# A 3x3 convolution as 32-row products over resident rows, and single pooled rows per strip for the attention

## The chip, the cores and the metric

The kernel runs on the 8 cores of one Trainium2 chip. Each core computes one image of the batch by the same program, and no core waits for another. The metric is device time in microseconds (us), that of the slowest core.

## What is computed

Two layers on x of 8 x 32 channels x 512 x 512, all float32:

```
x = x + sigmoid(conv7x7([max_c(f), mean_c(f)]) + b) * f       # layer 0
    f = conv1x1([xb * gate, xb]) + conv_b,  xb = groupnorm(x)
    gate = sigmoid((max_2x2(xb) + mean_2x2(xb)) * mlp_w + 2 * mlp_b)
x = x + conv3x3(groupnorm(x)) + bias                          # layer 1
```

`groupnorm` has 16 groups of 2 channels over the whole image, so each layer needs the statistics of its whole input before it can begin. The 7x7 convolution goes from 2 planes (maximum and mean over channels) to 32 channels, the 3x3 one from 32 to 32. Below, y is layer 0's result.

## The kernel before

A tile is 8 image rows: 128 partitions are 4 strips (`SUB`) of 2 rows times 32 channels, and 1024 columns are a strip's 2 rows. There are 64 tiles (`TILES`) of 512 KB.

First pass: all x tiles are loaded, last tile first, into `xt`, a ring of 16 slots (`XRING`), and VectorE takes their statistics (L631). The last 16 loaded stay for the second pass.

Layer 0 runs in steps, and each engine's instructions stand in this order by step. TensorE: L500 and L518 (the 1x1 convolution, 128x128 weights), L510 (8 transposes of the tile before), L528 (transpose of pooled values), L541 (7x7 convolution of the tile seven steps back). VectorE: L669 to L688 (argument of the gate), L699 and L700 (maximum and sum over channels of the transposed tile), L708 (x times gate), L717 (f times the attention, seven to eight steps late). ScalarE: L403 (mixed out of PSUM), L412 (pooled values), L425 (gate), L434 (sigmoid of the attention), L439 (squares for the statistics). GpSimd: L321 and L333 (the sum that is y).

The pooled rows go through DRAM (`pooled_scratch`): SP, the sync engine's queue, stores them (L228, twice, as two copies in which consecutive row pairs follow each other in memory) and loads them back as taps for the 7x7 convolution: `im` has 126 partitions (9 rows x 2 planes x 7 shifts, `WIN7`), each 1032 long, one buffer for each half tile of 4 rows; L541 uses it twice, shifted by a row. Each product is 126x64: two output rows of 32 channels, and the other half tile goes to the other 64 columns of the array. `im` has three slots, so the taps of a tile wait for L541 of three tiles before. SP also stores y (L259), in an order in which the rows of a pair lie together, and loads x for the steps from 16 on (L266), all in one queue: per step pooled rows, y, x, taps.

Layer 1 (L567 to L578): for each tile, SP loads windows of y from DRAM (L281, `win`, 1024 KB: 128 partitions are 4 rows x 32 channels, and consecutive windows overlap by half). For each of two output-row pairs and each of three column shifts there is one 128x64 product to the lower and one to the upper 64 columns of the array, 12 in a tile, with 64 = two output rows x 32 channels. A row outside the three of an output row has zero weights. The identity (+ x) is added to the weights of the middle shift (`c3_f`). ScalarE evicts (L454) and stores the output (L464). The borders of the image are rows filled with the mean, `mrow`.

A float32 matmul stands in the trace as two records, called passes here; a "round" is the time in which products on disjoint parts of the array run once.

Of the kernel before, what the change touches and what calls it, by code (L numbers as in the profile page):

```python
# [15 lines left out]
ALU = mybir.AluOpType  # L16
ACT = mybir.ActivationFunctionType
# [3 lines left out]
P = 128  # L21
# [12 lines left out]
WIN7 = K7 + 2  # L34
TAPS = WIN7 * 2 * K7
TAPS_8 = (WIN7 - 1) * 2 * K7
SROW = W + K7 + 1
TWO_ROWS = SROW + W
# [3 lines left out]
PAIRS = ROWS // 2  # L42
W3 = W + 2
ROW_PAIRS = H // 2

XRING = 16
MRING = 10
IMRING = 3
WRING = 3
# [9 lines left out]
LEAD_X = 8  # L59
SP_POOLED = TILES - 4  # L60
# [3 lines left out]
CHUNKS = list(range(1, TILES)) + [0]  # L64
# [11 lines left out]
def build(nc, x, mlp_w, mlp_b, conv_wt, conv_b, att_wt, att_b, c3_wt, c3_b,  # L76
          ident_c, group_c, group_win_c, chscale_c, icentre_c, out):
    with ExitStack() as ctx:
# [12 lines left out]
        pooled_d = nc.dram_tensor("pooled_scratch", (SH, 2, 2, SROW), F32, kind="Internal").ap()  # L91

        y_d = nc.dram_tensor("y_scratch", ((ROW_PAIRS + 1) * C * 2, W), F32, kind="Internal").ap()
# [7 lines left out]
        ps_parx, ps_pary = ps[:, 7, 256:260], ps[:, 7, 260:264]  # L101
# [6 lines left out]
        def c3_bank(i, u):  # L108
            return ps[:, i % 2 * 2 + u, :]

# [3 lines left out]
        group_win = sb("group_win", [P, P])  # L114
        chscale = sb("chscale", [P, 1])
        icentre = sb("icentre", [P, 64])
        mix_w = sb("mix_w", [P, 2, P])
        mix_s = sb("mix_s", [P, 2, P])
        att_w = sb("att_w", [P, 64])
        att_s = sb("att_s", [P, 64])  # L120
        c3_w = sb("c3_w", [P, 3, 64])
        c3_s = sb("c3_s", [P, 3, 64])
        c3_f = sb("c3_f", [P, 64])
# [12 lines left out]
        win = sb("win", [P, WRING, PAIRS, W3])  # L136
# [4 lines left out]
        work = sb("work", [P, 3, N])  # L141
        prod = work[:, 0:2, :]
        ot = work[:, 0:WRING, :].rearrange("p s (u w) -> p s u w", u=2)
        stat = sb("stat", [P, 2, STATS])
        statT = sb("statT", [STATS, 3, P])
        im = sb("im", [P, IMRING, 2, TWO_ROWS])
# [23 lines left out]
        pad_rows = sem("pad_rows")  # L170
# [23 lines left out]
        win_in = sems("win_in", WRING)  # L194
        c3_done = sems("c3_done", 2)
        out_done = sems("out_done", 2)
        o_out = sems("o_out", WRING)


        def y_tile(k):  # L200

            return bass.AP(y_d.tensor, (k * SUB * C * 2 + 1) * W, [[2 * W, P], [2 * C * W - W, 2], [1, W]])

        def y_windows(k):
            return bass.AP(y_d.tensor, k * PAIRS * C * 2 * W, [[W, P], [2 * C * W, PAIRS], [1, W]])

        def y_border(last):
            at = (ROW_PAIRS * C * 2 + 1) * W if last else 0
            return bass.AP(y_d.tensor, at, [[2 * W, C], [1, W]])

        def pooled_rows(k, copy):

            row = k * ROWS + 3 - copy
            return bass.AP(pooled_d.tensor, (4 * row + copy) * SROW + 3, [[2 * SROW, 2 * ROWS], [1, W]])

        def taps(k, h):
            return bass.AP(pooled_d.tensor, (k * ROWS + 4 * h) * 4 * SROW,
                           [[2 * SROW, 2 * (WIN7 - 1)], [1, K7], [1, TWO_ROWS]])  # L220

        def last_taps(k, h):
            return bass.AP(pooled_d.tensor, (k * ROWS + 4 * h + WIN7 - 1) * 4 * SROW,
                           [[1, K7], [2 * SROW, 2], [1, TWO_ROWS]])

        def store_pooled(eng, n):
            for copy in range(2):
                eng.dma_start(pooled_rows(n, copy), statT[:, n % 3, :]).then_inc(pooled_out[n % 3], 16)  # L228
# [5 lines left out]
        def _(sp):  # L234
# [7 lines left out]
            def load_taps(n):  # L242
                slot = n % IMRING


                for tile in ([0, 1] if n == 0 else [min(n + 1, TILES - 1)]):
                    sp.wait_ge(pooled_out[tile % 3], 32 * (tile // 3 + 1))

                if n >= IMRING:
                    sp.wait_ge(att_done, n - IMRING + 1)  # L250
                for h in range(2):
                    sp.dma_start(im[0:TAPS_8, slot, h, :], taps(n, h)).then_inc(im_in[slot], 16)  # L252
                    sp.dma_start(im[TAPS_8:TAPS, slot, h, :], last_taps(n, h)).then_inc(im_in[slot], 16)  # L253

            def store_y(n):
                slot = n % XRING

                sp.wait_ge(y_done, n + 1)
                sp.dma_start(y_tile(n), xt[:, slot, :].rearrange("p (r w) -> p r w", r=2)).then_inc(y_out[slot], 16)  # L259
# [8 lines left out]
            def load_window(i):  # L268
                k, slot = CHUNKS[i], i % WRING


                if k:
                    for n in ([0, 1, 2] if i == 0 else [min(k + 1, TILES - 1)]):
                        sp.wait_ge(y_out[n % XRING], 16 * (n // XRING + 1))

                if k in (0, TILES - 1):
                    sp.wait_ge(pad_rows, 32)

                if i >= WRING:
                    sp.wait_ge(c3_done[1], i - WRING + 1)  # L280
                sp.dma_start(win[:, slot, :, 1:1 + W], y_windows(k)).then_inc(win_in[slot], 16)  # L281


            sp.wait_ge(zeroed, 16 * -(-4 * SH // P))
            for step in range(TILES):
                if step < SP_POOLED:

                    sp.wait_ge(statT_done, step + 1)
                    store_pooled(sp, step)
                if step < SP_POOLED and step >= LAG_STORE:  # L290
                    store_y(step - LAG_STORE)
                if XRING <= step + LEAD_X < TILES:
                    load_x(step + LEAD_X)

                if 0 <= step + LEAD_X - TILES < WRING:
                    load_window(step + LEAD_X - TILES)
                if step >= 2:
                    load_taps(step - 2)
            load_taps(TILES - 2)
            load_taps(TILES - 1)  # L300
            for n in range(SP_POOLED - LAG_STORE, TILES):
                store_y(n)


            for i in range(WRING, TILES):
                if i == WRING:

                    sp.wait_ge(y_ready, 1)
                    sp.dma_start(y_border(False), mrow[0:2 * C:2, :]).then_inc(pad_rows, 16)
                    sp.dma_start(y_border(True), mrow[0:2 * C:2, :]).then_inc(pad_rows, 16)  # L310
                load_window(i)
# [28 lines left out]
        def _(act):  # L340
            def root(which, par):
# [5 lines left out]
                (ident[:, :], ident_c), (group[:, :], group_c), (group_win[:, :], group_win_c),  # L347
                (chscale[:, :], chscale_c), (icentre[:, :], icentre_c),
# [5 lines left out]
            ]  # L354
            assert len(small_loads) == SMALL_LOADS
# [4 lines left out]
            act.wait_ge(zeros_set, 4)  # L360
            loads = []
            for s in range(SUB):
                for part in range(2):
# [3 lines left out]
            whole, below, row = K7 * 2 * K7, 2 * 2 * K7, 2 * K7  # L367
            loads.append((att_w[0:whole, 0:C], att_wt[:, :]))
            loads.append((att_w[below:TAPS_8, C:2 * C], att_wt[0:whole - row, :]))
            loads.append((att_w[TAPS_8:TAPS, C:2 * C],  # L370
                          att_wt[whole - row:whole, :].rearrange("(t d) c -> d t c", t=2)))
            for r in range(2):
                for dy in range(3):
                    row = r + dy
                    at = row // 2 * 64 + row % 2
                    loads.append((c3_w[at:min(at + 64, P):2, :, r * C:(r + 1) * C],
                                  c3_wt[dy].rearrange("d c o -> c d o")))
# [5 lines left out]
            rows = pooled_d.rearrange("h t n w -> (h t n) w")  # L383
            for at in range(0, 4 * SH, P):
                m = min(P, 4 * SH - at)
                act.dma_start(rows[at:at + m, :], zeros[0:m, :]).then_inc(zeroed, 16)
# [7 lines left out]
            for step in range(STEPS + 1):  # L394
# [10 lines left out]
                n = step - LAG_STAT - 1  # L405
                if 0 <= n < TILES:

                    act.wait_ge(st_done, n + 1)

                    if n >= 3:  # L410
                        act.wait_ge(pooled_out[n % 3], 32 * (n // 3))
                    act.activation(statT[:, n % 3, :], ps_st, ACT.Copy).then_inc(statT_done, 1)  # L412

                    if n >= SP_POOLED:
                        act.wait_ge(statT_done, n + 1)
                        store_pooled(act, n)
                n = step
                if n < TILES:
# [3 lines left out]
                    if n >= 1:  # L422
# [5 lines left out]
                                   bias=px[:, 7:8], scale=px[:, 6:7]).then_inc(gate_done, 1)  # L428
                n = step - LAG_SIG
# [16 lines left out]
            for i, k in enumerate(CHUNKS):  # L446
                slot = i % WRING

                if i >= WRING:
                    act.wait_ge(o_out[slot], 16 * (i // WRING))  # L450
                for u in range(2):

                    act.wait_ge(c3_done[u], i + 1)
                    act.activation(ot[:, slot, u, :], c3_bank(i, u), ACT.Identity, bias=py[:, 9:10])\  # L454
                        .then_inc(out_done[u], 1)

                    if i == TILES - 1:
# [350 lines left out]
```

## Time and profile before

| | us |
|---|---|
| three runs | 995.98, 1002.84, 1015.26 |
| median | 1002.84 |
| the profiled execution's own time | 1005.86 |
| its span on core 0, the slowest | 1003.7 |
| busy in it: PE, DVE, ACT, POOL | 790.6, 506.5, 360.8, 229.9 |
| spans of the eight cores | 979.0 to 1003.7 |

The profile shows one execution on its slowest core. PE is TensorE's matmuls, PEld its weight loads, DVE is VectorE, ACT is ScalarE, POOL is GpSimd; a name with q (SPq, ACTq) is that engine issuing a transfer. L576 is line 576 of the kernel. "[0.52 <-issue]" behind a row is idle time of the engine before it and what ended it. The groups of rows that the prediction rests on stand further below.

### The profile page before, as it was taken

The page shows a single profiled execution, that of the slowest core. Times are in us where ns is not written, and L with a number is a line of the kernel's source. Part 1 is how long each engine was busy: PE and PEld are TensorE (multiplying, and loading weights), DVE is VectorE, ACT ScalarE, POOL GpSimd, SP SyncE. Part 2 cuts the span into 40 slices and gives each one's busy share as a digit, 9 for nine tenths or more (in the row PEclk, how much of TensorE's full clock was granted, in tenths as well). Part 3 has the DMA queues.
Part 4 walks back from the last instruction along what each step waited for, and adds up shares of the span by engine and source line. Part 5 has one row for each costly group of instructions (what it writes and reads, how often), then busy time and mean ns, then how long its engine had stood idle before and what let it go on. Part 6 is the DMA issues. An engine that isn't in the chain of part 4 may idle for free.

```text
span 1003.7 us, 9883 instructions; the slowest of 8 cores (979.0 to 1003.7 us)
## 1 busy us (share of the span) xinstructions
PE 790.6 (79%) x3180; PEld 304.4 (30%) x3180; DVE 506.5 (50%) x746; ACT 360.8 (36%) x519; POOL 229.9 (23%) x132
## 2 busy tenths in 40 slices
PE   0000088998888778889898978599999999999998
PEld 0000034444333333334343333133333333333332
DVE  5588769998778877779787975320000000000000
ACT  0000123665445554446455544532222222222222
POOL 0000022454444444345444542510000000000000
PEclk9999999999989999989999998899999999999999
DMA  8999703799999999999999998968999999999997
GB/s 277 311 336 334 264 3 99 200 254 278 257 258 267 261 265 262 253 266 287 270 280 273 291 285 263 276 219 272 303 312 293 293 302 308 312 302 295 303 301 243
DMA packets 111177, 269.18 MB, mean 268 GB/s; under 512 B 12479, under 2 KB 21055, under 8 KB 111127
## 3 DMA queue, kind: packets, MB, share of 16 engines
q1 hardware_dynamic: 96096, 230.06, 79.7%
q10 hardware_dynamic: 15031, 38.50, 9.8%
q8 instruction: 26, 0.43, 0.2%
q14 instruction: 24, 0.20, 0.1%
HBM read 192.77 MB, written 75.74 MB: 268 GB/s over the span
## 4 chain that ended last, share of the span: by engine, by line
DMA 45%; PE 37%; SPq 11%; DVE 3%; issue 2%; ACT 2%; POOLq 0%; POOL 0%; ACTq 0%; DVEq 0%
PE ps L576 27%; DMA y_scratch<-xt 23%; DMA xt<-x_dram 9%; DMA win<-y_scratch 6%; DMA im<-pooled_scratch 4%; SPq L253 4%; SPq L252 3%; PE ps L500 3%; PE ps L518 3%; SPq L228 3%; PE ps L541 2%; DVE bnx L631 2%; DMA pooled_scratch<-statT 2%; PE ps L510 1%; SPq L240 1%
## 5 line engine op out<-in xcount | busy, mean ns | idle before, releaser
L576 PE MATMUL ps<-win,c_s 128*64 128x512 f32 x1024 | 241.3, 592 | 0.0
L333 POOL TENSOR_TENSOR xt<-xt,mixed 128x1024 f32<-128x1024 f32 x64 | 150.5, 2352 | 263.7 <-DVE hmax L688 236.3
L541 PE MATMUL ps<-im,att_s 126*64 126x512 f32 x512 | 142.1, 681 | 71.3 <-DMA im<-pooled_scratch 69.3
L454 ACT ACTIVATE work<-ps,py 128x512 f32<-128x512 f32 x128 | 87.9, 687 | 249.5 <-PE ps L576 249.5
L500 PE MATMUL ps<-xt,mix_s 128*128 128x512 f32 x256 | 134.4, 650 | 8.5 <-ACT mixed L403 8.5
L576 PE MATMUL ps<-win,c_f 128*64 128x512 f32 x512 | 132.2, 594 | 3.0 <-DMA win<-y_scratch 2.9
L403 ACT ACTIVATE mixed<-ps,px 128x1024 f32<-128x1024 f32 x64 | 71.3, 1113 | 166.2 <-PE ps L518 166.2
L717 DVE SCALAR_TENSOR_TENSOR mixed<-mixed,ps 128x1024 f32<-128x1024 f32 x64 | 78.0, 1219 | 92.1 <-ACT ps L434 92.0
L518 PE MATMUL ps<-work,mix_s 128*128 128x512 f32 x256 | 122.4, 601 | 0.9 <-DVE work L708 0.9
L321 POOL TENSOR_TENSOR vsum<-xt 128x512 f32<-128x512 f32 x64 | 81.5, 1273 | 164.6 <-DMA xt<-x_dram 115.1
L576 PEld LDWEIGHTS ps<-win,c_s 128*64 128x64 f32 x1024 | 73.0, 136 | 146.8 <-issue 146.8
L434 ACT ACTIVATE ps<-ps,attb 128x1024 f32<-128x1024 f32 x64 | 69.6, 1088 | 91.9 <-PE ps L541 90.8
L631 DVE BATCH_NORM_STATS2 bnx<-xt 128x6 f32<-128x512 f32 x128 | 82.0, 685 | 32.6 <-DMA xt<-x_dram 31.9
L484 PE MATMUL ps<-px,group 128*128 128x1 f32 x2 | 0.6, 348 | 120.7 <-DVEq L596 120.7
L708 DVE SCALAR_TENSOR_TENSOR work<-xt,px,ps 128x1024 f32<-128x1024 f32 x64 | 82.0, 1281 | 15.4 <-ACT ps L425 14.0
L541 PEld LDWEIGHTS ps<-im,att_s 126*64 126x64 f32 x512 | 33.7, 147 | 152.0 <-DMA im<-pooled_scratch 101.8
L699 DVE TENSOR_REDUCE stat<-ps 128x32 f32<-128x1024 f32 x64 | 78.0, 1218 | 2.4 <-PE ps L510 2.4
L700 DVE TENSOR_REDUCE stat<-ps 128x32 f32<-128x1024 f32 x64 | 77.8, 1215 | 0.0
L500 PEld LDWEIGHTS ps<-xt,mix_s 128*128 128x128 f32 x256 | 46.5, 202 | 100.3 <-issue 100.3
L439 ACT ACTIVATE mixed<-xt,px 128x1024 f32<-128x1024 f32 x64 | 73.0, 1140 | 3.6 <-POOL xt L333 3.5
L510 PEld LDWEIGHTS ps<-ident,mixed 128*128 128x128 f32 x512 | 60.0, 141 | 34.6 <-issue 33.8
L510 PE MATMUL ps<-ident,mixed 128*128 128x128 f32 x512 | 66.4, 273 | 0.0
(78 smaller groups left out, 349.1 us busy)
## 6 DMA issues: line engine op xcount, KB each, us to landing
win<-y_scratch SPq DMA_DIRECT2D x64, 1024.0 KB, 9.3
im<-pooled_scratch SPq DMA_DIRECT2D x128, 451.5 KB
xt<-x_dram SPq DMA_DIRECT2D x112, 512.0 KB, 15.7
y_scratch<-xt SPq DMA_DIRECT2D x64, 512.0 KB, 10.9
out_dram<-work ACTq DMA_DIRECT2D x63, 512.0 KB, 8.0
im<-pooled_scratch SPq DMA_DIRECT2D x128, 56.4 KB
pooled_scratch<-zeros ACTq DMA_DIRECT2D x16, 260.0 KB
pooled_scratch<-statT SPq DMA_DIRECT2D x120, 32.0 KB, 8.4
```

The source lines that it names most:

```text
L321: pool.tensor_tensor(vsum[:, n % 2, :], xt[:, slot, 0:W], xt[:, slot, W:N], ALU.add)\
L333: pool.tensor_tensor(xt[:, slot, :], xt[:, slot, :], mixed[:, n % MRING, :], ALU.add)\
L454: act.activation(ot[:, slot, u, :], c3_bank(i, u), ACT.Identity, bias=py[:, 9:10])\
L500: pe.matmul(ps_mix[:, r, :], mix_s[:, 1, :], xt[:, slot, r * W:(r + 1) * W], start=True, stop=False)
L510: last = pe.transpose(ps_tr[:, b // CH, b % CH * P:b % CH * P + P], mixed[:, n % MRING, b * P:(b + 1) * P], ident[:, :])
L518: last = pe.matmul(ps_mix[:, r, :], mix_s[:, 0, :], prod[:, n % 2, r * W:(r + 1) * W], start=False, stop=True)
L541: last = pe.matmul(att_banks(n)[64 * h:64 * h + 64, r, :], att_s[0:TAPS, :], im[0:TAPS, slot, h, r * SROW:r * SROW + W], start=True, stop= ...
L576: last = pe.matmul(bank[64 * g:64 * g + 64, :], w, win[:, slot, 2 * g + u, dx:dx + W], start=(at == 0), stop=(at == 2))
L631: last = dve.bn_stats(bnx[:, n, r, :], xt[:, slot, r * W:(r + 1) * W])
L699: dve.tensor_reduce(dst[:, 0], src, AX_X, ALU.max)
L708: dve.scalar_tensor_tensor(out=prod[:, new % 2, :].rearrange("p (r w) -> p r w", r=2), in0=xt[:, new % XRING, :].rearrange("p (r w) -> p r ...
L717: dve.scalar_tensor_tensor(out=mixed[:, n % MRING, :], in0=mixed[:, n % MRING, :], scalar=1.0, in1=att_banks(n).rearrange("p a n -> p (a n ...
```

## The change

**Taps.** `im` now holds, for each strip of 2 output rows, 8 rows x 2 planes x 7 shifts = 112 partitions of 512 columns; a tile has 4 such loads. The weights exist twice (`att_s[:, r, :]`, for the upper and lower of the two output rows), and each product is 112x32, with the four strips in the four 32-column parts of the array. One copy of the pooled rows is stored, by ScalarE, right behind `statT`; the gate stands ahead of `statT` in ScalarE's order.

**Resident y.** `xt` has 26 slots. The first 38 tiles (`STORED`) are stored as plain tiles and loaded back in layer 1; the other 26 stay. Stores of y and loads of x are issued in 4 of 5 steps (`paced`).

**Layer 1.** It reads `xt` itself, tiles two at a time in 32 phases, last tiles first. For each strip (32 partitions) there are "inside" products, 32x64: the strip's two rows to the strip's own two output rows, 2 rows x 3 shifts; and "across" products, 32x32: the lower row to the strip below, the upper row to the strip above, 3 shifts. The even tile of a phase writes the lower half of the array's columns, the odd tile (`h` = 1) the upper half. Nine turns make a phase: inside products 2 to 6, the first inside product of the next phase, three across; the odd tile is `LAG_ODD` = 3 turns behind. Banks alternate between two sets of 4. ScalarE evicts two banks of a phase, VectorE two, then VectorE adds a correction to the first and last column (`edges`), since shifted products now have 511 columns and no padding.

Core of the diff:

```diff
-XRING = 16
+XRING = 26
...
+PHASES = TILES // 2
+LAG_ODD = 3
+STORED = TILES - XRING
...
+LAG_LOAD = 10
+PACE = 5, 4
...
+def paced(first, n):
+
+    return first + n * PACE[0] // PACE[1]
...
+            def load_y(k):
+                slot = k % XRING
+
+                sp.wait_ge(y_out[slot], 16 * (k // XRING + 1))
+
+                held = k + XRING
+                if held % 2:
+                    sp.wait_ge(c3_done[0], PHASES - held // 2)
+                    sp.wait_ge(c3_done[1], PHASES - held // 2)
...
+            for f in range(PHASES):
+                slot, banks = f % OTRING, f % 2 * 4
+
+                if f >= OTRING:
+                    act.wait_ge(o_out[slot], 32 * (f // OTRING))
+                act.wait_ge(c3_done[0], f + 1)
+                act.wait_ge(c3_done[1], f + 1)
+                act.activation(ot[:, slot, 0:2, :], ps[:, banks:banks + 2, :], ACT.Identity, bias=py[:, 9:10])\
+                    .then_inc(out_act, 1)
...
-                        for h in range(2):
-                            last = pe.matmul(att_banks(n)[64 * h:64 * h + 64, r, :], att_s[0:TAPS, :],
-                                             im[0:TAPS, slot, h, r * SROW:r * SROW + W], start=True, stop=True)
+                        for s in range(SUB):
+                            last = pe.matmul(att_banks(n)[s * C:(s + 1) * C, r, :], att_s[0:TAPS, r, :],
+                                             im[0:TAPS, slot, s, :], start=True, stop=True)
...
+            def inside(h, f, i, strip):
...
+                if i == 0 and strip == 0:
+                    y_loaded(tile)
...
+                    if f >= 2:
+                        pe.wait_ge(out_act, f - 1)
+                        pe.wait_ge(out_dve, f - 1)
+                last = pe.matmul(ps[64 * h:64 * h + 64, banks + strip, to],
+                                 c3_in_s[lanes, row, dx, :, :].rearrange("p a c -> p (a c)"),
+                                 y_row(tile, row, lanes)[:, at], start=(i == 0), stop=False)
+                if i == 5 and strip == SUB - 1:
+                    last.then_inc(c3_half[h], 1)
...
+            def across(h, f, i, strip):
...
+                    pe.wait_ge(c3_half[h], f + 1)
...
+                pe.matmul(ps[64 * h:64 * h + C, banks + below, to], c3_next[lanes, 1, dx, :],
+                          y_row(tile - (strip == SUB - 1), 1, lanes)[:, at], start=False, stop=(dx == 2))
+                last = pe.matmul(ps[64 * h + C:64 * h + 64, banks + above, to], c3_next[lanes, 0, dx, :],
+                                 y_row(tile + (strip == 0), 0, lanes)[:, at], start=False, stop=(dx == 2))
...
+            for t in range(9 * PHASES + LAG_ODD):
+                for strip in range(SUB):
+                    turn(0, t, strip)
+                    turn(1, t - LAG_ODD, strip)
...
+                dve.tensor_scalar(ot[:, slot, 2:4, :], ps[:, banks + 2:banks + 4, :], py[:, 9:10], None, ALU.add)\
+                    .then_inc(out_dve, 1)
```

**How it moves instructions.** TensorE in layer 1, before; `c_f` and `c_s` are the convolution's weights, 64x512 is the shape of the result, and the rows are one tile:

```order
L576 MATMUL ps<-win,c_f 64x512 [waits out_done0,win_in1]
L576 MATMUL ps<-win,c_f 64x512
L576 MATMUL ps<-win,c_s 64x512 x4
L576 MATMUL ps<-win,c_f 64x512 [waits out_done1]
L576 MATMUL ps<-win,c_f 64x512
L576 MATMUL ps<-win,c_s 64x512 x4
```

And after (lines of the changed kernel), one of the rounds in which the even half works across (L583, L585) while the odd half works inside (L563):

```order
L583 MATMUL ps<-xt,c_next 32x512 [waits c3_half0]
L585 MATMUL ps<-xt,c_next 32x512
L563 MATMUL ps<-xt,c_in_s 64x511
L583 MATMUL ps<-xt,c_next 32x512
L585 MATMUL ps<-xt,c_next 32x512
L563 MATMUL ps<-xt,c_in_s 64x511
L583 MATMUL ps<-xt,c_next 32x512
L585 MATMUL ps<-xt,c_next 32x512
L563 MATMUL ps<-xt,c_in_s 64x511
L583 MATMUL ps<-xt,c_next 32x512
L585 MATMUL ps<-xt,c_next 32x512
L563 MATMUL ps<-xt,c_in_s 64x511
```

A round is now 12 products of two sizes, one strip after the other. SP's queue in the middle of layer 0, one step before:

```order
L228 DMA pooled_scratch<-statT 16x4x128 x2
L259 DMA y_scratch<-xt 128x2x512
L266 DMA xt<-x_dram 128x1024
L252 DMA im<-pooled_scratch 112x1x1032
L253 DMA im<-pooled_scratch 14x1x1032
L252 DMA im<-pooled_scratch 112x1x1032
L253 DMA im<-pooled_scratch 14x1x1032
```

And after, four steps and the beginning of a fifth:

```order
L260 DMA xt<-x_dram 128x1024
L253 DMA y_scratch<-xt 128x1024
L247 DMA im<-pooled_scratch 112x1x512 x4
L260 DMA xt<-x_dram 128x1024
L247 DMA im<-pooled_scratch 112x1x512 x4
L260 DMA xt<-x_dram 128x1024
L253 DMA y_scratch<-xt 128x1024
L247 DMA im<-pooled_scratch 112x1x512 x4
L260 DMA xt<-x_dram 128x1024
L253 DMA y_scratch<-xt 128x1024
L247 DMA im<-pooled_scratch 112x1x512 x4
L253 DMA y_scratch<-xt 128x1024
```

The pooled stores have left SP's queue, and x and y are missing in one step of five. They stand now in ScalarE's order, of which this is one step after:

```order
L380 ACTIVATE mixed<-ps,px 128x1024
L390 ACTIVATE ps<-hmax,px 128x512
L401 ACTIVATE statT<-ps 64x128
L223 DMA pooled_scratch<-statT 16x4x128
L412 ACTIVATE ps<-ps,attb 128x1024
L417 ACTIVATE mixed,ysq<-xt,px 128x1024
```

## Rows read from the trace of the kernel before

**Rows 1.** Busy time of the engines by stretch (A to E), with columns.
```profile
core 0: us, PE busy (x) PEld busy (x) DVE busy (x) ACT busy (x) POOL busy (x), PEclk, DMA share, GB/s
0.00:126.70 126.70, 2.15 (x7) 1.93 (x8) 89.68 (x150) 2.97 (x4) 1.47 (x5) 1.00 0.90 302
126.70:241.20 114.50, 103.68 (x368) 46.52 (x367) 101.37 (x141) 54.69 (x78) 43.72 (x27) 1.00 0.59 159
241.20:605.70 364.50, 309.66 (x1128) 132.15 (x1127) 290.37 (x408) 188.15 (x271) 161.28 (x90) 0.95 0.99 270
605.70:665.60 59.90, 43.45 (x147) 15.30 (x144) 24.69 (x51) 27.00 (x39) 23.45 (x10) 0.86 0.92 274
665.60:1000.40 334.80, 331.71 (x1539) 108.50 (x1537) 0.42 (x2) 87.26 (x128) 0.00 (x0) 1.00 0.91 292
```

**Rows 2.** L669 (vmax) from step 18 on: count, durations, first and last start.
```profile
L669 DVE TENSOR_TENSOR vmax<-xt x46: 685/686/689, 241.2 to 605.7; 128x512 f32<-128x512 f32 x46
```

**Rows 3.** Timeline of one step in B: start us, duration us, engine, line, operation.
```profile
207.37 0.69 DVE L669 TENSOR_TENSOR vmax<-xt 128x512 f32<-128x512 f32 x1
...
207.62 1.88 PE L518 MATMUL ps<-work,mix_s 128*128 128x512 f32 x4
...
209.54 1.11 ACT L403 ACTIVATE mixed<-ps,px 128x1024 f32<-128x1024 f32 x1 [2.25 <-PE ps L518]
209.54 1.94 PE L541 MATMUL ps<-im,att_s 126*64 126x512 f32 x8
...
211.41 1.98 PE L500 MATMUL ps<-xt,mix_s 128*128 128x512 f32 x4
211.51 1.28 DVE L708 SCALAR_TENSOR_TENSOR work<-xt,px,ps 128x1024 f32<-128x1024 f32 x1
211.53 1.09 ACT L434 ACTIVATE ps<-ps,attb 128x1024 f32<-128x1024 f32 x1
...
212.71 1.21 DVE L717 SCALAR_TENSOR_TENSOR mixed<-mixed,ps 128x1024 f32<-128x1024 f32 x1
...
213.23 0.93 PE L510 MATMUL ps<-ident,mixed 128*128 128x128 f32 x7
...
213.85 0.69 DVE L669 TENSOR_TENSOR vmax<-xt 128x512 f32<-128x512 f32 x1
```

**Rows 4.** List of waits in C: waiting us in total, times, longest.
```profile
PEld ps L541 <- DMA im<-pooled_scratch: 76.8, 38, 4.7
```

**Rows 5.** List of DMA issues: count, KB each, median us to landing.
```profile
im<-pooled_scratch SPq DMA_DIRECT2D x128, 451.5 KB
...
y_scratch<-xt SPq DMA_DIRECT2D x64, 512.0 KB, 10.9
...
im<-pooled_scratch SPq DMA_DIRECT2D x128, 56.4 KB
...
out_dram<-work ACTq DMA_DIRECT2D x2, 256.0 KB, 2.1
```

**Rows 6.** Timeline of weight loads in E.
```profile
800.57 0.15 PEld L576 LDWEIGHTS ps<-win,c_s 128*64 128x64 f32 x2 [0.28 <-issue]
801.00 0.15 PEld L576 LDWEIGHTS ps<-win,c_s 128*64 128x64 f32 x2 [0.28 <-issue]
```

**Rows 7.** Chain of work near 665 us: start, duration, what.
```profile
665.07 0.65 PE ps L559 x12
```

**Rows 8.** The page's group of the convolution's matmuls.
```profile
L576 PE MATMUL ps<-win,c_s 128*64 128x512 f32 x1024 | 241.3, 592 | 0.0
```

**Rows 9.** Chain of work through D.
```profile
596.33 14.61 DMA im<-pooled_scratch
...
621.66 0.54 ACTq L228
...
630.36 7.08 DMA pooled_scratch<-statT
...
639.46 7.14 DMA im<-pooled_scratch
```

More of the change, by code:

```diff
@@ L192, in build, with out_rows, pooled_rows, taps @@
         y_out = sems("y_out", XRING)
-        win_in = sems("win_in", WRING)
+        y_in = sems("y_in", XRING)
+        c3_half = sems("c3_half", 2)
         c3_done = sems("c3_done", 2)
[L196 to L224, printed above, removed]
+        out_act = sem("out_act")
+        out_dve = sem("out_dve")
+        out_whole = sem("out_whole")
+        o_out = sems("o_out", OTRING)
+        sums_set = sem("sums_set")
+        def out_rows(f, h):
+            tile = (PHASES - 1 - f) * 2 + h
+            return bass.AP(out.tensor, tile * P * N, [[N, 2 * C], [64 * N, 2], [1, N]])
+        def pooled_rows(k):
+            return bass.AP(pooled_d.tensor, (k * ROWS + 3) * 2 * SROW + 3, [[SROW, 2 * ROWS], [1, W]])
+        def taps(k, s):
+            return bass.AP(pooled_d.tensor, (k * ROWS + 2 * s) * 2 * SROW, [[SROW, 2 * IM_ROWS], [1, K7], [1, W]])
         def store_pooled(eng, n):
-            for copy in range(2):
-                eng.dma_start(pooled_rows(n, copy), statT[:, n % 3, :]).then_inc(pooled_out[n % 3], 16)
+            eng.dma_start(pooled_rows(n), statT[:, n % 3, :]).then_inc(pooled_out[n % 3], 16)
         block = ctx.enter_context(nc.Block())
@@ new lines, in _ @@
+            for step in range(TILES + 2):
+                taps_first = step >= TILES - 4
+                if taps_first and step < TILES + 2:
+                    load_taps(step - 2)
+                for n in range(STORED):
+                    if paced(LAG_STORE, n) == step:
+                        store_y(n)
+                    if paced(LAG_LOAD, n) == step:
+                        load_x(n + XRING)
+                if step >= 2 and not taps_first:
+                    load_taps(step - 2)
@@ L314, in _ @@
+            for k in reversed(range(STORED)):
+                load_y(k)
         @block.gpsimd
@@ L354, in _ @@
             ]
+            for s in range(SUB):
+                small_loads.append((centre[s * C:(s + 1) * C, :], ident_c[0:C, 0:C]))
             assert len(small_loads) == SMALL_LOADS
@@ L555, in _ @@
             keep_warm(2)
             pe.wait_ge(agg_ready[1], 3)
-            for g in range(2):
-                for dx in range(3):
-                    last = pe.matmul(ps_pary[64 * g:64 * g + 64, 2:3], c3_s[:, dx, :], py[:, 4:5],
-                                     start=(dx == 0), stop=(dx == 2))
+            for dx in range(3):
+                last = pe.matmul(ps_pary[:, 2 + dx:3 + dx], c3_sum[:, dx, :, :].rearrange("c s o -> c (s o)"),
+                                 py[0:C, 7:8], start=True, stop=True)
@@ new lines, in turn @@
+            def turn(h, t, strip):
+                if not 0 <= t < 9 * PHASES:
+                    return
+                f, i = divmod(t, 9)
+                if t == 0:
+                    inside(h, 0, 0, strip)
+                if i < 5:
+                    inside(h, f, i + 1, strip)
+                elif i == 5:
+                    if f + 1 < PHASES:
+                        inside(h, f + 1, 0, strip)
+                else:
+                    across(h, f, i - 6, strip)
+            pe.wait_ge(conv_ready, 1)
@@ new lines, in _ @@
+            both = edges[:, :].rearrange("p (s e) -> p s e", s=1).broadcast_to([P, SUB, 2])
+            for f in range(PHASES):
+                slot, banks = f % OTRING, f % 2 * 4
+                if f >= OTRING:
+                    dve.wait_ge(o_out[slot], 32 * (f // OTRING))
+                dve.wait_ge(c3_done[0], f + 1)
+                dve.wait_ge(c3_done[1], f + 1)
+                dve.tensor_scalar(ot[:, slot, 2:4, :], ps[:, banks + 2:banks + 4, :], py[:, 9:10], None, ALU.add)\
+                    .then_inc(out_dve, 1)
+                dve.wait_ge(out_dve, f + 1)
+                dve.wait_ge(out_act, f + 1)
+                ends = ot[:, slot, :, 0:W:W - 1]
+                dve.tensor_tensor(ends, ends, both, ALU.add).then_inc(out_whole, 1)
```

265 lines of the change are left out of this document (126 added, 139 removed).

## Prediction

> **What bounds the kernel now.** I read the busy times of stretches first, cut where the work changes [rows 1]. Core 0, the slowest, spans 1003.70 us. Stretch A, the first 126.70 us, is the first pass over x. B and C are the 64 steps of layer 0: step 18 (counted from 0) begins at 241.2 and step 63 at 605.7 [rows 2], so B is 18 steps in 114.50 us, with DMA at 0.59 of its time, and C 45 steps in 364.50 us, with DMA at 0.99 and 270 GB/s. D, 59.90 us, drains the last tiles and makes the second normalisation. E, 334.80 us, is the 3x3 convolution: PE is busy 331.71 of it and the granted clock is 1.00, the 2.4 GHz level. The last 3.30 us evict and store.
>
> Next, one step of B in order of time [rows 3]. From 207.37 to 213.85, 6.48 us, VectorE goes from one vmax to the next, and the rows say of no operation of it that it waited. TensorE is as full: L518, L541, L500 and L510 follow each other, and L518 comes again at 207.62 + 6.48 = 214.10. So 6.48 us is the floor of a step, set by two engines at once. In C a step takes 364.50/45 = 8.10 us. The list of waits says for what: the weight loads of L541 waited 76.8 us in 38 waits for the transfer of `im` [rows 4]. The bytes agree: per tile 2 x 451.5 + 2 x 56.4 KB of taps, 512 of x, 512 of y [rows 5] and 64 of pooled rows, 2104 KB or 2.15 MB, at 270 GB/s 7.98 us. C is bound by DMA, 1.6 us a step above the two engines.
>
> E is bound by TensorE. A tile is 12 matmuls of 128x64, two column halves side by side, so 6 rounds, 384 in all. A round is two passes, and a pair of weight loads starts every 0.43 us [rows 6]: 334.80/384 = 0.872 us a round with the few stalls, 0.858 without. The two loads of a pair take 0.15 together, hardly more than the 0.14 of one, so the halves really run at once.
>
> **What the change does, part by part.**
>
> *Rounds of the convolution.* Two tiles now take 9 rounds instead of 12: 32 x 9 = 288, plus 3 for the lag of the odd half, 291. At 0.858 us this is 249.7 us. The matmuls rise from 768 to 3072: 8 in a round where both halves work inside, 12 in the 189 rounds where one half works across; and no row of before shows row tiles at all. The bounds: if all of a round runs at once, 249.7 us. If the issue of instructions binds, the dearest row is L510, 8 transposes from 213.23 to 214.10, 0.109 us each [rows 3]: 12 of them 1.31 us, so E = 189 x 1.31 + 102 x 0.87 = 336. The nearer row is L559, 6 matmuls of one column in 0.65 us [rows 7] with a drain of 0.16 in it (L576 lasts 0.592 and holds its columns 0.43 [rows 8]): 0.08 each, E = 189 x 0.96 + 102 x 0.858 = 269. In L559 three matmuls in a row queue for the same half, so a stream over eight tiles should be quicker, and the mixed rounds need 0.858/12 = 0.072. I stay near the low end and add 5 us for the waits below: E = 255, a gain of 80.
>
> *New waits on TensorE in E.* (a) The products across wait for `c3_half`, raised a round earlier; the round between, 0.86 us, hides the 0.16 of drain and the wake-up. (b) A phase's first products wait for both evictions of the same banks, two rounds or 1.72 us after the last product into them. ScalarE needs 1.11 us for 1024 columns from PSUM (L403), VectorE 1.21 (L717), and an engine wakes 0.05 after the last matmul (L434 after L541) [rows 3]; with the drain about 1.5 us there and back. Cover 0.2 us; each 0.1 us beyond it costs 32 x 0.1 = 3 us, since all of TensorE's queue stands behind the wait. That is what the 5 us is for.
>
> *Resident y.* 26 tiles of y stay in SBUF: x is loaded again and y stored and reloaded for 38 tiles only, 4 in 5 steps, and no windows are read. In E 19.9 MB of y and 33.6 MB of output in 255 us are 210 GB/s, against 292 now [rows 1]. A y load is issued about 12 phases, 90 us, ahead of its use and a transfer of its size lands in 10.9 [rows 5]: free.
>
> *Taps.* Four transfers of 112 x 2 KB per tile, 0.92 MB, replace 1.04, and one pooled store replaces two. A step of C moves 0.92 + 0.8 x 1.05 + 0.03 = 1.79 MB. At the measured 270 GB/s that is 6.63 us, at E's 292 it is 6.13; the floor is 6.48. The packets of the taps halve in length, which could cost rate: a tenth less, 243 GB/s, gives 7.37 us. SP issues some 6 transfers of about 0.55 us a step, 3.3 us, well inside it. I take 6.62: C = 298, a gain of 66. Bounds 45 x 6.48 = 292 and 45 x 7.37 = 332.
>
> *Attention in four column strips.* 8 matmuls, four at a time, are 2 rounds, as now 4 matmuls, two at a time, 1.94 us with the drain [rows 3]. No change; but a start dearer by 0.1 us would make a step 6.58 and cost 6 us, as TensorE has no slack.
>
> *Pooled stores on ScalarE.* An issue of 0.54 us [rows 9] now stands ahead of L434's sigmoid. In rows 3 it starts at 211.53 and ends at 212.62, just before L717 at 212.71; now it starts about 212.0 and L717 waits 0.4 us. Hidden once: VectorE then runs later against TensorE, whose L518 has slack (L708 ends at 212.79, L518 starts at 214.10). Without this cover 63 x 0.4 = 25 us. The gate, moved ahead, ends earlier; nobody waits for it.
>
> *Drain, D.* 16.4 MB pass in it now (274 GB/s [rows 1]): 11 stores of y and three windows besides the taps. Three waits of its chain are transfers, 14.61 us (5.3 of it in D), 7.08 and 7.14 [rows 9], and the granted clock is 0.86. With 8 tiles of taps alone in the queues, the last pooled store and taps need about 3 us each (a 256 KB store lands in 2.1 [rows 5]): 8 saved; 8 from the first wait and the late steps behind it; 4 from a TensorE that idles less at the 1.2 GHz level. D = 40, a gain of 20; bounds 34 and 52. In the normalisation one operation of 384 columns replaces several small ones: nothing.
>
> *End.* Eviction of 1024 columns (1.2), the edge correction (0.2) and 1 MB of stores instead of 512 columns and 256 KB: 6.5 us against 3.3.
>
> Sum: 126.7 + 114.5 + 298 + 40 + 255 + 6.5 = 840.7 us of span. The execution's own time was 1005.86, 2.2 above its span, so 843; the median of the three runs is 3.0 below that execution: **840 us**.
>
> **Rivals.**
> 1. *Products of two sizes do not run together.* A change of shape costs something even now: L541 ends at 211.48, its last pass 0.16 before, and L500 starts only at 211.41, 0.09 us late [rows 3]. If every change between 64 and 32 columns emptied the array, a mixed round would be 8 pieces one after another, 8 x 0.858 = 6.9 us, and E 189 x 6.9 + 102 x 0.858 = 1390: about 1975 in all. It turns slower from a mean round of (334.8 + 66 + 20 - 3)/291 = 1.44 us. For it: the 0.09. Against it: the 0.09 is small, and two tiles of one size overlap fully [rows 6]. Chance 0.09.
> The Trainium skill, TensorEngine Tiling (Array Packing), Key Properties, says that a change of the tiling mode, and not just of the tile, drains TensorE. By that rule this kernel goes the way of rival 1, if a 32x64 and a 32x32 product are two modes; the trace agrees only with the 0.09 us between 64 and 128 columns. Its Theoretical Speedup table gives up to 16 for 32x32 tiles, which no row here shows.
> 2. *Issue binds E.* At 0.109 us a matmul E = 336 and nothing is gained there: 840 + 81 = 921. For it: 3072 matmuls. Against: L559. Chance 0.08.
> 3. *DMA still binds C.* At 243 GB/s C = 332, so 874; with a drain of 52, 886. For it: packets of 2 KB, and a rate needed as high as now. Against: E moves 292 GB/s with its windows in 2 KB. Chance 0.17.
> 4. *ScalarE's longer step is not hidden.* 840 + 25 = 865. Chance 0.05.
> 5. *No change.* C and D gain but a round costs about 1.4 us, between rivals 1 and 2: chance 0.02.
>
> **How the numbers follow.** The forecast keeps 0.59; its own range is 823 (C 292, D 34, E 250) to 860. The range wanted leaves out rivals 1, 2 and 5, 0.19, and takes in 3 and 4 with some of E at 269: 823 to 900. Faster by over 2% (about what a measurement of this kernel can tell): 0.59 + 0.08 + 0.17 + 0.05 = 0.89; within 2%: 0.02; slower: 0.09.
>
> **What would show it.** In the profile after: steps of C at 6.5 to 6.7 us, DMA share below 0.97, and waits of L541 for `im` under 20 us; a round of E of 0.858 to 0.88 us with the loads of all row strips starting within 0.2 us, and no wait of PE for `out_act` or `out_dve`. I am wrong if PE idles at each change of size, if the starts in mixed rounds spread over more than 0.43 us, if steps of C stay near 8, or if fetching instructions, 24 in a mixed round, cannot keep up.

## The result: slower by a factor of 3.38, and all of it in the convolution

| | before | after |
|---|---|---|
| median of four runs, us | 1006.29 | 3382.63 |
| lowest and highest | 995.98, 1015.26 | 3381.8, 3428.27 |
| ratio, 95% interval | | 3.384 (3.322 to 3.446) |
| the profiled execution's own time | 1005.86 | 3381.8 |
| its span | 1003.7 (core 0) | 3380.0 (core 4) |

In some executions, of the kernel before too, two or four cores show a lower granted clock (0.84 to 0.96) and take longer, so that e1 below has 1038.2 and 1195.72 us and e9 1401.92 and 1628.95, where the first is used, and all three of e5b are of this kind, where the cores at the full clock are used.

Busy times of the changed kernel by stretch, with the columns of [rows 1]. The cuts are near, not at, the marks used in the text: step 18 begins at 237.7 (next row), the first product of the convolution at 581.4.

```profile
core 4: us, PE busy (x) PEld busy (x) DVE busy (x) ACT busy (x) POOL busy (x), PEclk, DMA share, GB/s
127.60:242.00 114.40, 104.96 (x474) 46.69 (x473) 104.99 (x149) 57.27 (x82) 46.04 (x28) 1.00 0.54 159
242.00:535.90 293.90, 288.78 (x1464) 124.75 (x1463) 280.55 (x398) 187.79 (x267) 159.54 (x90) 0.99 0.94 261
535.90:581.90 46.00, 37.34 (x214) 13.14 (x216) 25.05 (x50) 26.65 (x39) 23.51 (x10) 0.96 0.48 137
581.90:3371.00 2789.10, 2789.10 (x6144) 379.51 (x6136) 45.57 (x66) 34.51 (x31) 0.00 (x0) 0.53 0.07 19
3371.00:3380.00 9.00, 0.36 (x8) 0.00 (x0) 1.46 (x2) 1.11 (x1) 0.00 (x0) 0.63 0.50 117
```

Step 18 begins at 237.7 and step 63 at 535.9:

```profile
L718 DVE TENSOR_TENSOR vmax<-xt x46: 683/686/689, 237.7 to 535.9; 128x512 f32<-128x512 f32 x46
```

So C is 298.2 us where [rows 1, 2] had 364.5, and up to the convolution the kernel is 84 us ahead (665.6 against 581.4). Then E takes 2790 us where it took 334.8. In it PE is busy all the time, the other engines hardly (46 us at most), DMA is at 0.07, and the granted clock is 0.53, mostly the 1.2 GHz level. The page's slices of the clock and its groups for the convolution:

```profile
PEclk9999999555555555555555555555555555555555
...
L563 PE MATMUL ps<-xt,c_in_s 32*64 32x511 f32 (+1 forms) x3072 | 1517.4, 992 | 0.0
L583 PE MATMUL ps<-xt,c_next 32*32 32x512 f32 x1530 | 1369.4, 1007 | 0.0
L585 PE MATMUL ps<-xt,c_next 32*32 32x512 f32 x1530 | 1367.4, 1007 | 0.0
```

L583 and L585 are each busy 1367 to 1369 us and L563 1517: the first two overlap each other almost wholly, and with L563 hardly at all (1517 + 1369 = 2886, against 2790). The timeline shows it. First a stretch with three pure turns (both halves work inside), then one in the middle of a mixed turn (one half works across), last one in which the clock falls:

```profile
1026.50 5.42 PE L563 MATMUL ps<-xt,c_in_s 32*64 32x511 f32 x48
...
1977.02 1.06 PE L583 MATMUL ps<-xt,c_next 32*32 32x511 f32 x1
1977.03 1.06 PE L585 MATMUL ps<-xt,c_next 32*32 32x511 f32 x1
1977.87 1.05 PE L583 MATMUL ps<-xt,c_next 32*32 32x511 f32 x1
1977.88 1.05 PE L585 MATMUL ps<-xt,c_next 32*32 32x511 f32 x1
1978.86 1.96 PE L563 MATMUL ps<-xt,c_in_s 32*64 32x511 f32 x2
1980.75 1.06 PE L583 MATMUL ps<-xt,c_next 32*32 32x511 f32 x1
...
2986.13 1.07 PE L563 MATMUL ps<-xt,c_in_s 32*64 32x511 f32 x2
2987.12 0.61 PE L583 MATMUL ps<-xt,c_next 32*32 32x512 f32 x1
...
2987.57 0.59 PE L583 MATMUL ps<-xt,c_next 32*32 32x512 f32 x1
...
2990.07 1.07 PE L563 MATMUL ps<-xt,c_in_s 32*64 32x511 f32 x2
2991.07 1.03 PE L583 MATMUL ps<-xt,c_next 32*32 32x512 f32 x1
...
2991.90 1.06 PE L583 MATMUL ps<-xt,c_next 32*32 32x512 f32 x1
```

The pure turns, 48 records (24 products) in 5.42 us, run eight products at a time even at the lower clock: 24 x 2 passes of 0.85 one after another would be 41 us. In the mixed turn one pair L583 and L585, side by side, takes its two passes (1977.02, 1977.87); only then does the one L563 start, at 1978.86; and the next pair waits until 1980.75. Call such a stretch of products of one size a piece. Each piece lasts 1.87 us: two passes of 0.85 and about 0.16 in which the array empties. At the 2.4 GHz level a piece is 0.99 us (2986.13 to 2987.12). The strips alternate one by one, so a mixed turn is 8 pieces: 15 us at the low clock, against the 0.858 forecast. At 2991.07 the passes go from 0.45 apart (2987.12 and 2987.57) to 0.83 (2991.07 and 2991.90): the clock falls although PE is never idle.

### The profile page after: what moved, and what is told of

Read it like the earlier page. It is cut to its first block, busy times and chain, and to the rows that moved or that the text cites. A ratio compares the mean times of both kernels' runs of the same rounds, so it can differ in the third digit from the quotient of the medians.

```text
span 3380.0 us, 19947 instructions; the slowest of 8 cores (3370.5 to 3380.0 us)
## 1 busy us (share of the span) xinstructions
PE 3222.7 (95%) x8292; PEld 566.0 (17%) x8292; DVE 548.6 (16%) x823; ACT 310.3 (9%) x423; POOL 230.6 (7%) x132
## 4 chain that ended last, share of the span: by engine, by line
PE 93%; DMA 4%; SPq 1%; DVE 1%; ACT 1%; issue 0%; POOL 0%; POOLq 0%; DVEq 0%; ACTq 0%
PE ps L563 43%; PE ps L583 39%; PE ps L476 3%; PE ps L517 3%; PE ps L494 3%; DMA xt<-x_dram 3%; PE ps L486 1%; DMA im<-pooled_scratch 1%; SPq L247 1%; DMA pooled_scratch<-statT 1%; SPq L235 1%; DVE bnx L663 0%; PE ps L585 0%; ACT mixed L380 0%; PE ps L504 0%
## 5 line engine op out<-in xcount | busy, mean ns | idle before, releaser
L563 PE MATMUL ps<-xt,c_in_s 32*64 32x511 f32 (+1 forms) x3072 | 1517.4, 992 | 0.0
L583 PE MATMUL ps<-xt,c_next 32*32 32x512 f32 x1530 | 1369.4, 1007 | 0.0
L585 PE MATMUL ps<-xt,c_next 32*32 32x512 f32 x1530 | 1367.4, 1007 | 0.0
L818 DVE TENSOR_SCALAR mixed<-ps,py 128x1024 f32<-128x1024 f32 x32 | 41.1, 1283 | 2743.0 <-PE ps L585 2743.0
L563 PEld LDWEIGHTS ps<-xt,c_in_s 32*64 32x64 f32 x3072 | 243.8, 200 | 1258.7 <-issue 1258.5
L583 PEld LDWEIGHTS ps<-xt,c_next 32*32 32x32 f32 x1530 | 130.6, 132 | 1147.4 <-issue 1141.5
L431 ACT ACTIVATE mixed<-ps,py 128x1024 f32<-128x1024 f32 x32 | 35.6, 1113 | 2757.8 <-PE ps L585 2757.8
L517 PE MATMUL ps<-im,att_s 112*32 112x512 f32 x1024 | 125.1, 607 | 12.1 <-DMA im<-pooled_scratch 10.5
L585 PEld LDWEIGHTS ps<-xt,c_next 32*32 32x32 f32 x1530 | 130.2, 132 | 0.0
L494 PE MATMUL ps<-prod,mix_s 128*128 128x512 f32 x256 | 120.6, 593 | 0.9 <-DVE prod L757 0.9
L757 DVE SCALAR_TENSOR_TENSOR prod<-xt,px,ps 128x1024 f32<-128x1024 f32 x64 | 81.5, 1273 | 7.4 <-ACT ps L390 7.4
L766 DVE SCALAR_TENSOR_TENSOR mixed<-mixed,ps 128x1024 f32<-128x1024 f32 x64 | 77.9, 1218 | 21.4 <-ACT ps L412 21.4
L412 ACT ACTIVATE ps<-ps,attb 128x1024 f32<-128x1024 f32 x64 | 69.6, 1087 | 43.4 <-ACT statT L401 32.8
```

The costliest lines, as they stand in the source:

```text
L494: last = pe.matmul(ps_mix[:, r, :], mix_s[:, 0, :], prod[:, n % 2, r * W:(r + 1) * W], start=False, stop=True)
L517: last = pe.matmul(att_banks(n)[s * C:(s + 1) * C, r, :], att_s[0:TAPS, r, :], im[0:TAPS, slot, s, :], start=True, stop=True)
L563: last = pe.matmul(ps[64 * h:64 * h + 64, banks + strip, to], c3_in_s[lanes, row, dx, :, :].rearrange("p a c -> p (a c)"), y_row(tile, row ...
L583: pe.matmul(ps[64 * h:64 * h + C, banks + below, to], c3_next[lanes, 1, dx, :], y_row(tile - (strip == SUB - 1), 1, lanes)[:, at], start=F ...
L585: last = pe.matmul(ps[64 * h + C:64 * h + 64, banks + above, to], c3_next[lanes, 0, dx, :], y_row(tile + (strip == 0), 0, lanes)[:, at], s ...
L757: dve.scalar_tensor_tensor(out=prod[:, new % 2, :].rearrange("p (r w) -> p r w", r=2), in0=xt[:, new % XRING, :].rearrange("p (r w) -> p r ...
```

## The experiments

Each changes only what its diff says, shortened here and against the changed kernel; e5, e5b, e7 and e8 have e2's `LAG_ODD = 0` besides. e2, e3, e4 and e8 are single executions. The kernel before ran beside them, at 1002.54 us (one run), 998.91 and 1001.25 (medians of 7 and 11).

**The same products, grouped by size.** e1: in each turn the four strips of the even half come first, then the four of the odd half: two changes of size instead of eight.

```diff
-                for strip in range(SUB):
-                    turn(0, t, strip)
-                    turn(1, t - LAG_ODD, strip)
+                for h in range(2):
+                    for strip in range(SUB):
+                        turn(h, t - LAG_ODD * h, strip)
```

> Only the order inside a turn changes: first the four strips of the even half, then the four of the odd half. A mixed turn then has 2 changes between 32x64 and 32x32 instead of 8. Theory S (each change of size empties the array, two passes of 0.43 us plus about 0.13 us at the 2.4 GHz level; 0.85 plus 0.15 at the 1.2 GHz level): 189 x 2 x 0.99 + 102 x 0.86 = 462 us for the convolution, 1050 in all if the clock stays at its upper level, about 1390 if it falls to the lower one. Theory B (what serialises is that strips write into each other's PSUM banks while the other half works inside): the convolution stays near 2790 us, 3380 in all.

The execution took 1038.2 us. Its row for the convolution, and its timeline (the eight pairs of L583 and L585 of a piece start between 805.36 and 805.40, and their second passes between 805.81 and 805.86):

```profile
581.30:1027.60 446.30, 446.30 (x6145) 98.27 (x6144) 46.12 (x68) 34.52 (x31) 0.00 (x0) 1.00 0.45 119
```

```profile
805.36 0.61 PE L583 MATMUL ps<-xt,c_next 32*32 32x511 f32 x1
...
806.37 1.09 PE L563 MATMUL ps<-xt,c_in_s 32*64 32x512 f32 x8
807.39 0.61 PE L583 MATMUL ps<-xt,c_next 32*32 32x511 f32 x1
```

The same 3072 products, from the same buffers, into the same banks: 446 us instead of 2790, with the order alone changed. Within a piece all products of one size run at once; between pieces nothing overlaps. A piece takes 1.01 to 1.02 us, 0.15 over two passes. This is the forecast of theory S; theory B would have had 2790 again.

**Between the two.** e9 takes the strips two by two, so a mixed turn has four changes.

```diff
+                for pair in range(0, SUB, 2):
+                    for h in range(2):
+                        for strip in range(pair, pair + 2):
+                            turn(h, t - LAG_ODD * h, strip)
```

> As e1, but the strips of a half are issued two by two, so a mixed turn has 4 changes of size where the changed kernel has 8 and e1 has 2. Theory S: a piece takes 1.015 us at the 2.4 GHz level (e1) and 1.87 at the 1.2 GHz level, as the pieces of the changed kernel, so the 189 mixed turns cost 189 x 4 x 1.015 = 767 or 189 x 4 x 1.87 = 1414 us: 855 or 1500 us for the convolution, 1450 or 2100 in all. If instead the cost came from the number of products in flight and not from the changes, it would be near e1's 446.

```profile
581.00:1394.00 813.00, 810.52 (x6120) 155.33 (x6105) 46.63 (x64) 35.68 (x32) 0.00 (x0) 1.00 0.25 65
```

```profile
1000.26 1.07 PE L563 MATMUL ps<-xt,c_in_s 32*64 32x511 f32 x4
1001.26 0.61 PE L583 MATMUL ps<-xt,c_next 32*32 32x511 f32 x1
...
1002.25 1.07 PE L563 MATMUL ps<-xt,c_in_s 32*64 32x511 f32 x4
```

The execution took 1401.92 us, the convolution 813, a piece 1.0. Pieces times price gives it: 189 x 4 x 1.0 = 756, and 102 pure turns at 0.858 are 88, less one piece of 1.0 at each of 31 changes of phase, where the last inside piece of one mixed turn runs together with the first of the next: 813 (the expectation had left these out). The same sum with eight pieces is 1569 at the 2.4 GHz level. The other 1220 us or so of the changed kernel are its clock, for its pieces take 0.98 to 1.0 us where the clock is up and 1.84 to 1.89 where it is down: with four changes the granted clock is 1.00, with eight 0.53. What runs in parallel differs: two strips in a piece here, one strip there.

**No mixed turns.** e2: both halves in step.

```diff
-LAG_ODD = 3
+LAG_ODD = 0
```

> The odd tile no longer lags: both halves work inside in the same turns and across in the same turns, 288 turns with 64 changes of size. Theory S: 288 x 0.858 + 64 x 0.13 = 256 us for the convolution, 847 in all, if 16 products can be issued in a turn of 0.858 us (0.054 each); if issue costs 0.08 us each, the 96 turns across take 1.28 us and the total is 890. Theory B: the turns across stay serial, 96 x 8 or more x 0.86 = over 660 us, above 1400 in all.

876.77 us. Its convolution, and one phase of its timeline:

```profile
578.60:866.10 287.50, 284.32 (x6145) 117.64 (x6145) 46.14 (x68) 34.61 (x31) 0.00 (x0) 1.00 0.71 185
```

```profile
728.15 0.61 PE L583 MATMUL ps<-xt,c_next 32*32 32x512 f32 x1
...
731.48 5.40 PE L563 MATMUL ps<-xt,c_in_s 32*64 32x511 f32 x96
736.81 0.61 PE L583 MATMUL ps<-xt,c_next 32*32 32x512 f32 x1
```

Six inside turns take 5.33 us, six times 0.863 and one emptying of 0.15; three across turns 3.33 us (728.15 to 731.48), 1.11 each where two passes and the emptying spread over three would be 0.91. An across turn has 16 products: 3.33/48 = 0.069 us each. I read that as the price of issue, which rival 2 put at 0.08 to 0.109. 32 phases of 8.66 us are 277; the rest is the gaps in PE (3.2 us) and single slower phases. Timed again:

> The kernel of e2 again, timed: 877 us, about 0.875 of the kernel before. Its convolution of 32 x 8.66 us (192 inside turns of 0.858, 96 across turns bound by issue at 1.07, 64 changes of about 0.15) plus some waits for instructions.

877.35 us, median of six (874.35 to 883.37), against 1001.25: 0.879 (0.874 to 0.885). This beats both kernels.

**One size everywhere.** e3 keeps the lag of three and the order strip by strip, and cuts each inside product into two of 32x32; e4 is the same without the lag.

```diff
-                last = pe.matmul(ps[64 * h:64 * h + 64, banks + strip, to],
-                                 c3_in_s[lanes, row, dx, :, :].rearrange("p a c -> p (a c)"),
-                                 y_row(tile, row, lanes)[:, at], start=(i == 0), stop=False)
+                for a in range(2):
+                    last = pe.matmul(ps[64 * h + C * a:64 * h + C * a + C, banks + strip, to],
+                                     c3_in_s[lanes, row, dx, a, :],
+                                     y_row(tile, row, lanes)[:, at], start=(i == 0), stop=False)
```

> The lag of 3 turns stays, but each inside product of 32x64 is made as two of 32x32, so no change of size is left and every turn has 16 products. Theory S: 291 x 0.858 = 250 us, 841 in all, if 0.054 us of issue per product suffices; at 0.08 us each 291 x 1.28 = 372, 963 in all. Theory B: as slow as the changed kernel, about 3380.

> Both together: 32x32 everywhere and no lag, 288 turns of 16 products. Theory S: 288 x 0.858 = 247, 838 in all, within 5 us of the run with the lag; both halves now free their banks at once, and the banks are asked for again 5 turns later. If issue binds at 0.08 us: 960. Theory B: above 1400.

956.02 and 955.03 us; the convolution is 365.6 in both.

```profile
579.70:945.30 365.60, 328.44 (x9218) 196.62 (x9217) 46.19 (x68) 34.54 (x31) 0.00 (x0) 0.98 0.56 146
```

```profile
751.64 0.63 PE L564 MATMUL ps<-xt,c_in_s 32*32 32x512 f32 x3 [0.73 <-issue]
```

With the odd half three turns behind, the strips alternating and the same banks written as in the changed kernel, but one size, nothing is serialised: the lag, the order and the banks are harmless by themselves, the change of size is not. In 37 us of the 365.6 PE stands idle, 32 times; the other 328 are 0.071 for each of 4608 products. (The 372 us of the expectation for issue at 0.08 came near the total by luck.) All 32 gaps end 1.2 to 1.6 us after a transfer of PE's instructions (16 KB, one per 64 products, 5.1 us apart in the mean); that link is read from the trace and was not tried.

**Can the issue be hidden?** In e2 the inside turns leave the issuing side some slack, but the wait of the across products for `c3_half` is met only one turn before them. e5 puts three inside turns of the next phase between, e5b two, so that this wait is met earlier; the sequence of sizes, six inside turns and three across, stays as in e2.

```diff
+AHEAD = 3
...
+                if i < 6 - AHEAD:
+                    inside(h, f, i + AHEAD, strip)
+                elif i < 6:
                     if f + 1 < PHASES:
-                        inside(h, f + 1, 0, strip)
+                        inside(h, f + 1, i - (6 - AHEAD), strip)
```

> As the run without lag (e2), but three inside turns of the next phase, not one, stand between the last inside product of a phase and its products across. In e2 the 48 products of the three turns across took 3.33 us, 0.069 each: bound by issue (16.7 ns for each of four records). Theory I (issue): with three turns of 8 products, which need 0.54 of 0.858 us each, TensorE's sequencer gets ahead, a phase needs 96 x 0.067 = 6.4 us of issue for 7.7 of array: convolution 288 x 0.858 + 64 x 0.1 + 4 = 257 us, 847 in all. Theory A (32x32 products are slower in the array itself): no gain against e2's 287.5, 877 in all.

> The same with two inside turns ahead. Theory I: half of the gain or more, 850 to 862 in all. Theory A: 877.

No. e5 has 892.42 us (four runs), 0.891 (0.880 to 0.901) of the kernel before, with a convolution of 300 us. e5b has 902.51 (three runs), with two cores of its profile at a granted clock of 0.96; the other six span 869 to 875 us in the profiled execution, as e2's do (866 to 875), so e5b is no gain and no loss. Most phases of e5 are still 5.33 and 3.33 us: only the first 16 products across start at the array's pace, the rest again every 0.067. Single phases of e5 are longer, and PE's idle time in them is only about 6 us; what lengthens them is open.

The expectation had said that no gain would speak for theory A, that 32x32 products are slower in the array itself. Against it stands the first across turn, whose 16 products start within 0.12 us of 728.15 and whose second passes follow after 0.45 us, at the full pace; only from the 17th product on do starts come one by one. So I keep to issue, with at most 16 products ahead, but this is read from the trace, and no run separates the two.

**Layer 0.** e7 is e2 with the old ring of 16 tiles: 48 tiles of y instead of 38 are stored and loaded, with a store and a load of x in every step; e8 is e2 with the pooled stores back on SP.

```diff
-XRING = 26
+XRING = 16
...
-PACE = 5, 4
+PACE = 1, 1
```

> e2 with 16 slots for x and y instead of 26, so 48 tiles instead of 38 are stored and loaded again, in every step: 2.0 MB a step instead of 1.79. If layer 0 was freed by its bytes, at 270 GB/s a step takes 7.4 us instead of 6.49 from step 18 on, 877 + 35 to 45 = 915 in all; if the smaller taps alone did it, 877 to 885.

In e2 the step in front of step 18 begins at 234.0 and step 63 at 531.7: 46 steps of 6.47 us, the floor of a step that the prediction read in B. In e7 they are 234.0 and 545.2, 6.77 a step, so the ten more tiles that stay are worth 13.5 us of layer 0. The expectation had 35 to 45 us for a layer bound by its bytes at 270 GB/s, and at most 8 for one that is not; it is between them, as the rate rises to 289 GB/s. The wait for taps comes back, to 30.7 us, with DMA at 1.03:

```profile
PEld ps L517 <- DMA im<-pooled_scratch: 30.7, 33, 2.5
```

```profile
235.00:542.00 307.00, 294.89 (x1504) 126.17 (x1502) 288.20 (x410) 191.45 (x272) 163.72 (x91) 1.00 1.03 289
590.00:905.00 315.00, 311.49 (x6108) 123.30 (x6119) 47.18 (x71) 34.57 (x31) 0.00 (x0) 0.91 0.68 184
```

Its whole time, 923.01 us (two runs), is near the 915 of the first case by chance: this core's clock was 0.91 in the convolution.

```diff
+            sp.wait_ge(zeroed, 16 * -(-2 * SH // P))
             for step in range(TILES + 2):
-
+                if step < TILES:
+                    sp.wait_ge(statT_done, step + 1)
+                    store_pooled(sp, step)
...
-                    store_pooled(act, n)
```

> e2 with the pooled rows stored by SP's queue again. Theory H (the issue on ScalarE is hidden, as VectorE runs later once): within 3 us of 877. Rival 4 of the prediction: 15 to 25 us faster.

876.61 us against 876.77, one execution each: the ScalarE store neither costs nor gains.

## Why the prediction was wrong

**Rounds of the convolution: this step failed.** It said that a mixed round takes 0.858 us, like a pure one, and E = 255. Pure rounds do (0.863 in e2); mixed ones take 8 pieces, 15 us. Rival 1 describes what happened. I gave it 0.09 because the 0.09 us late start of L500 in [rows 3] looked small, and because [rows 6] show two tiles overlapping. But rows 6 have products of one size, and rows 3 have one change in 2 us: neither could show whether two sizes share the array. The small number was a price of emptying, and the question was what cannot start until the array is empty. e1, e9, e2 and e3 settle it: the time follows the number of changes, 446 and 813 us for two and four in a turn, 2790 for eight (about 1570 by the sum at the high clock), and 287 with none mixed; and with the order of the changed kernel but one size nothing is serialised.

The Trainium skill, TensorEngine Tiling (Array Packing), Key Properties, says that changing the tiling mode, and not just the tile, drains TensorE. The trace agrees for 32x64 against 32x32, at 0.13 to 0.16 us for each change; e3, with one mode, has no drain.

**Rival 1's price was half the truth.** It gave E = 1390: 8 x 0.858 a turn. Two things were missing: the emptying, 0.13 us a piece or 189 x 8 x 0.13 = 197, and the clock, some 1220 us. In the changed kernel one strip of four is at work in each piece, and the granted clock falls to the 1.2 GHz level with PE 100% busy; with two strips at work (e9) it did not. Which part of that (strips at work, or the changes themselves) moves the clock was not separated.

**New waits on TensorE in E.** No wait of PE for `out_act` or `out_dve` appears, in the changed kernel or in e2, whose inside turns have the length forecast; they cost nothing, where 5 us were allowed.

**Issue (rival 2).** 0.067 to 0.069 us a product, below the 0.072 that the forecast needed. By that it would not have cost much in the rounds as forecast, which never ran; where 16 products fall in one turn, in e2 and e3, the 0.067 sets the time.

**Taps and resident y: the wait went as forecast, the exact hit is luck.** C is 298.2 us, forecast 298. 6.63 us a step at 261 GB/s; DMA share 0.94. But the forecast had every step just above the floor by its bytes, and the steps are at the floor, with a few long ones. The list of waits of the changed kernel in C, where [rows 4] had 76.8 us:

```profile
ACT ps L412 <- ACT statT L401: 25.5, 42, 0.6
...
PEld ps L517 <- DMA im<-pooled_scratch: 7.4, 4, 3.5
```

Of the 66 us gained about 14 are the ten more tiles that stay; the rest of the change in layer 0 (smaller taps, one pooled store instead of two, y stored as plain tiles) brings a step from 8.10 to 6.77 (e7), and its parts were not tried one by one. Rival 3, DMA still binding, is refuted: in e2 the steps average 6.47, the floor. In the changed kernel's own profile most are 6.4 to 6.75, and four long ones, 10.01 and 8.08 in a row, 7.53 and 7.05 in another, make up the difference.

**Pooled stores on ScalarE: as forecast, hidden.** The 0.6 us are there (25.5 us in 42 waits, above), and in the timeline of one step of B nothing follows from them:

```profile
209.02 0.54 ACTq L223 DMA_DIRECT2D pooled_scratch<-statT  x1
209.60 1.09 ACT L412 ACTIVATE ps<-ps,attb 128x1024 f32<-128x1024 f32 x1 [0.61 <-ACT statT L401]
209.68 1.27 DVE L757 SCALAR_TENSOR_TENSOR prod<-xt,px,ps 128x1024 f32<-128x1024 f32 x1
210.87 1.21 DVE L766 SCALAR_TENSOR_TENSOR mixed<-mixed,ps 128x1024 f32<-128x1024 f32 x1
```

L412 ends at 210.69, before L757 does (210.95), so L766 follows L757 at once. e8 shows the same from the other side. Rival 4 is refuted.

**Attention in four strips** takes 1.85 to 1.96 us in the chain below (L517), as the 1.94 before.

**Drain:** 45.4 us (535.9 to 581.4), forecast 40, within its bounds of 34 and 52. Of the three transfers in its chain [rows 9] one of 5.34 us is left:

```profile
537.56 1.85 PE ps L517 x16
...
548.45 1.96 PE ps L517 x16
...
552.34 5.34 DMA im<-pooled_scratch
557.68 0.04 issue
557.72 3.50 PE ps L517 x16
...
563.67 2.37 POOL xt L314
```

The rows of before show 19.5 us of transfers inside D (5.3, 7.08 and 7.14); 5.34 are left, which is 14 of the 14.5 us gained. The granted clock rose from 0.86 to 0.96 as expected, but the 5 us still missing were to come from it and from the late steps, and from 561.25 to 575.6 the chain is ScalarE, VectorE and GpSimd passing the last tiles on, not TensorE. **End:** 9 us, forecast 6.5.

Put together with e2, whose size of products never changes within a turn, span against span: steps end 7.5 us earlier than forecast (531.7 against 539.2), the drain is 7 longer, the convolution 32, the end 2: 875 instead of 840.7. So the forecast is 4% off a neighbour of this kernel, with the convolution 32 us short (issue in the across turns, which the changed kernel does not have bunched like that) and the early steps making up for part of it. For the kernel itself it had the wrong answer to one question, on which 2500 us hung.

## What to carry to other kernels

Here products of 32x64 and of 32x32 never ran together, not even on disjoint parts of the array. Put all of one size next to each other, and count the changes between sizes, each about 0.15 us plus all the overlap lost with it. In this kernel even two changes a turn (e1, 446 us of convolution) cost more than the smaller products save (334.8 before); the plain order without the lag gives 0.879 of the time. When a trace has no row of the very mixture that a change makes, its stake has to be weighed by what it could cost, and a small stall between two sizes is a sign that something is being waited for.

## What was not expected

- The clock fell to the 1.2 GHz level (0.53 mean) with PE busy for 2789 us without a pause, when a piece used one strip; in the profiled executions of e1, e2 and e9, with two strips or more at a time, it stayed at 1.00. Within the changed kernel the level follows the pieces too: 123 of its 1473 pieces take about 1 us, and every one of them is among the first six after a stretch of pure turns, in which all four strips of both halves work.
- Products of one size on 8 or 16 disjoint tiles start 7 ns apart (e1: 805.36, .36, .37, .38); in e2 and e5 that holds for the first 16 across, and beyond them each costs 0.067 us.
- In a long stream of small products PE is idle 37 us of 366 in e3 (9216 records) and 3.2 of 287.5 in e2 (6144).
